# The second sequence's q and k products moved into the prologue of an attention and feed-forward layer, with a reordered first turn

**Profile.** One profiled execution on the slowest core, in us unless ns is written; L12 is line 12 of the kernel. 1 busy time (PEld: TensorE's weight loads), 2 busy tenths in 40 slices (PEclk: granted clock), 3 DMA queues, 4 the chain that ended last, 5 costly groups with the idle time before them and its releaser, 6 DMA issues.

```text
span 342.3 us, 10586 instructions
## 1 busy us (share of the span) xinstructions
PE 312.3 (91%) x4116; PEld 144.8 (42%) x4116; DVE 232.5 (68%) x648; ACT 274.1 (80%) x312; POOL 52.5 (15%) x98
## 2 busy tenths in 40 slices
PE   7977858799998999999999999999998998889997
PEld 7963213144234433543354425442442233223576
DVE  5991596868885797768776887688846573433355
ACT  3326967998988899889988998989889997999511
POOL 7701050041002300050004100410021010200020
PEclk9996998999999999999999999999999999999999
DMA  5353112321215113231404130311221123000000
GB/s 156 109 156 124 32 34 79 114 90 63 66 60 156 35 58 101 63 92 61 123 14 139 61 106 17 124 61 53 70 95 61 33 94 114 13 2 3 33 1 31
DMA packets 21717, 24.77 MB, mean 72 GB/s; under 512 B 2096, under 2 KB 17712, under 8 KB 21680
## 3 DMA queue, kind: packets, MB, share of 16 engines
q1 hardware_dynamic: 20544, 23.06, 21.6%
q10 hardware_dynamic: 1136, 1.21, 1.1%
HBM read 15.36 MB, written 8.65 MB: 70 GB/s over the span
## 4 chain that ended last, share of the span: by engine, by line
PE 57%; ACT 20%; issue 12%; DVE 7%; ACTq 2%; DMA 1%; POOL 0%; POOLq 0%; DVEq 0%
PE oacc L928 24%; ACT probs L772 18%; PE side L855 17%; PE scores L913 8%; PE side L848 4%; PE scores L809 1%; PE scores L1021 1%; ACT osb L736 1%; DMA parts_dram<-parts 1%; DVE qk_c L1107 1%; ACTq L423 1%; ACT th L731 1%; DVE v_c L1107 1%; PE side L1021 1%; DVE ht L1164 0%
## 5 line engine op out<-in xcount | busy, mean ns | idle before, releaser
L772 ACT ACTIVATE probs<-scores 128x1536 f32<-128x1536 f32 (+1 forms) x256 | 248.4, 1025 | 38.0 <-PE scores L913 28.9
L928 PE MATMUL oacc<-probs,vaug 128*32 128x512 f32 x1024 | 138.3, 612 | 6.2 <-ACT osb L736 2.7
L913 PE MATMUL scores<-qst,kst 32*128 32x512 f16 x512 | 51.2, 389 | 13.8 <-ACT probs L772 10.7
L582 POOL TENSOR_SCALAR ve<-mv 128x4 f32<-128x4 f32 (+1 forms) x17 | 4.0, 235 | 230.4 <-DVE v_c L1107 136.2
L913 PEld LDWEIGHTS scores<-qst,kst 32*128 32x128 f16 x512 | 13.1, 91 | 57.2 <-ACT probs L772 44.6
L928 PEld LDWEIGHTS oacc<-probs,vaug 128*32 128x32 f32 x1024 | 20.4, 108 | 39.3 <-ACT probs L772 27.8
L855 PE MATMUL side<-x2T_parts,gu_parts 128*32 128x512 f16 x504 | 33.6, 379 | 0.7 <-DVE x2T_parts L1307 0.4
L1107 DVE SCALAR_TENSOR_TENSOR qk_c<-side,rs,wqkv 128x128 f32<-128x128 f32 x64 | 17.9, 344 | 15.2 <-PE side L855 14.9
L855 PEld LDWEIGHTS side<-wqkv,xT 128*32 128x32 f32 x736 | 21.5, 113 | 15.0 <-issue 13.4
L855 PEld LDWEIGHTS side<-x2T_parts,gu_parts 128*32 128x32 f16 x504 | 14.1, 96 | 29.6 <-issue 18.9
L855 PE MATMUL side<-wqkv,xT 128*32 128x128 f32 x736 | 25.2, 279 | 1.0 <-issue 1.0
(11 more groups left out here) (171 smaller groups left out, 320.1 us busy)
## 6 DMA issues: line engine op xcount, KB each, us to landing
parts_dram<-parts SPq DMA_DIRECT2D x15, 256.0 KB, 2.5
qst<-parts_dram SPq DMA_DIRECT2D x15, 256.0 KB, 2.7
kst<-parts_dram SPq DMA_DIRECT2D x15, 256.0 KB, 3.0
x_in<-in_x SPq DMA_DIRECT2D x8, 256.0 KB, 3.3
x_res<-in_x SPq DMA_DIRECT2D x8, 256.0 KB, 3.5
parts_dram<-parts SPq DMA_DIRECT2D x15, 128.0 KB, 1.9
xT<-in_xT SPq DMA_DIRECT2D x7, 256.0 KB, 3.4
out_dram<-y SPq DMA_DIRECT2D x7, 256.0 KB, 2.1
```

What stands on the lines that cost most here:

```text
L772: act.activation(out, src, ACT.Exp).then_inc(exp_done, 1)
L913: last = pe.matmul(scores[:, j if j < TRIPLE else TRIPLE + u % 2, :], kst[r, g, kt * P:(kt + 1) * P], qst[r, g, :], start=True, stop=True)
L928: last = pe.matmul(oacc[STRIP * j:STRIP * (j + 1), :], vaug[:, kt, NG * g + j, :], probs[:, kt, j, :], start=first, stop=last_of_half)
```

**Timings so far.**

| what | value |
|---|---|
| median of 3 runs | 344.26 us (343.06 to 344.77) |
| profiled execution: its own time | 344.02 us |
| profiled execution: span | 342.3 us, mean granted TensorE clock 0.985 |
| TensorE matmul busy | 312.3 us, 91% |
| ScalarE busy | 274.1 us, 80% |
| VectorE busy | 232.5 us, 68% |
| GpSimd (POOL) busy | 52.5 us, 15% |
| chain that ended last | PE 57%, ACT 20%, issue 12%, DVE 7%, ACT's queue 2%, DMA 1% |
| granted TensorE clock, 20 to 30 us and 30 to 36 us | 0.82 and 0.73 |

**Reference program.**

```python
x = L0_attn_x                                   # (8, 512, 128) f32
h = layernorm(x)
q = headnorm(h @ Wq + bq, q_scale, q_bias)      # (8, 512, 16, 8); so are k and v
probs = softmax(einsum('bqhd,bkhd->bhqk', q, k) * 8 ** -0.5)
x = x + einsum('bhqk,bkhd->bqhd', probs, v).reshape(8, 512, 128) @ Wo + bo
h = layernorm(x)                                # the gated part: weights are integers / 127
gate, up = h @ wg.T, h @ wu.T                   # hidden width 384
return x + (silu(gate) * up) @ wd.T
```

**Patch.**

- `f_q` and `f_k`, the q and k products of the second sequence, go from the first turn into the prologue, behind `a_v`; `a_rq` of the first sequence gets a bank of its own among the score banks. The other side pieces of the first turn move to earlier units, and the numbers of filler products change.
- The second sequence is loaded into `y` without a wait, and its statistics are made early on VectorE.
- The column for the shift rows is made earlier on GpSimd and spread by ScalarE; SyncE stores the rows before loading `x_res` and the third sequence.
- SyncE issues all stores of the first sequence's parts and both loads of the second group; ScalarE keeps only its own copies into `kst`.
- The squares of q and k of the second and third sequence go from ScalarE to VectorE.
- The high f16 parts of the gate and up weights go from GpSimd to ScalarE, the low ones to VectorE at the end of the first turn. VectorE's list of work in the first turn is reordered.

```diff
--- before
+++ after
@@ -60,9 +60,9 @@
 WARM_UP = 7
-WARM_NORM = 25
-WARM_AGAIN = 14
-WARM_FIRST = 4
+WARM_NEXT = 10
+WARM_AGAIN = 11
+WARM_FIRST = 9
 WARM_UNIT = 4
@@ -87,7 +87,7 @@
-FIRST_SIDE = {1: ["f_q"], 2: ["f_k"], 4: ["a_v"], 8: ["a_rq"], 9: ["a_rk"], 10: ["e_q"], 11: ["e_k"], 12: ["c_OT0"]}
+FIRST_SIDE = {1: ["a_v"], 5: ["a_rq"], 6: ["a_rk"], 7: ["e_q"], 8: ["e_k"], 12: ["c_OT0"]}
 BANK.update({"f_q": 0, "f_k": 1})
@@ -96,10 +96,10 @@
 IN_SUMS = ("a_v", 0)
-IN_SCORES = ("a_rk", 0)
-ELSEWHERE = (IN_SUMS, IN_SCORES)
...
-PROLOGUE = [("e_q", -2), ("e_k", -2), ("a_v", -1), ("a_rq", -1), ("a_rk", -1)]
+IN_SCORES = (("a_rq", 0), ("a_rk", 0))
+ELSEWHERE = (IN_SUMS, *IN_SCORES)
...
+PROLOGUE = [("e_q", -2), ("e_k", -2), ("a_v", -1), ("f_q", 0), ("f_k", 0), ("a_rq", -1), ("a_rk", -1)]
...
@@ -389,7 +390,7 @@
             if isinstance(b, int) and (piece, b) in ELSEWHERE:
-                return oacc[:, :] if (piece, b) == IN_SUMS else scores[:, TRIPLE + 1, :]
+                return oacc[:, :] if (piece, b) == IN_SUMS else scores[:, TRIPLE + IN_SCORES.index((piece, b)), :]
             return side[:, BANK[piece], :]
@@ -423,6 +424,8 @@
         def own_store(eng, which, part):
+            if which == 1:
+                eng.wait_ge(part_done, part + 1)
             for w, slot, step, n in PLACES[part]:
@@ -435,6 +438,10 @@
+        def x_of(b):
...
+            return y if isinstance(b, int) and b == 1 else x_in
...
         def load_xT(eng, b):
@@ -448,9 +455,10 @@
-                if not (isinstance(b, int) and b == 0):
+                if not (isinstance(b, int) and b < 2):
                     wait_apart(sp, mv1_done, NT * b, passed)
-                sp.dma_start(x_in[:, :, :], x_t[b, :, :, :]).then_inc(x_loaded, 16)
+                sp.dma_start(x_of(b)[:, :, :], x_t[b, :, :, :])\
+                  .then_inc(second_x_loaded if x_of(b) is y else x_loaded, 16)
@@ -508,17 +516,19 @@
             load_xT(sp, 1)
-            load_res(0)
             sp.wait_ge(shift_filled, 2)
...
                 sp.dma_start(stack[SHIFT_SLOT:P:SLOTS, 0, :], shift_fill[0:STRIP, which, :]).then_inc(group_loaded, 16)
+            load_res(0)
+            load_x(2)
             for part in range(2):
...
             for part in range(2):
-                own_store(sp, 0, part)
-            load_second_group(sp, 0, qst)
-            load_x(2)
+                for which in range(2):
+                    own_store(sp, which, part)
+            for which, stack in ((0, qst), (1, kst)):
+                load_second_group(sp, which, stack)
             sp.wait_ge(flag_ready, 1)
@@ -649,7 +659,7 @@
-            def shift_rows_filled():
+            def shift_column():
@@ -660,13 +670,11 @@
                     .then_inc(shift_step, 1)
-                pool.wait_ge(shift_step, 9)
-                pool.tensor_copy(shift_fill[:, 1, :], shift_col[:, 0:1].broadcast_to((P, S))).then_inc(shift_filled, 1)
             shift_units()
+            shift_column()
             norm_power(0, mv1, ve1, rs1, mv1_done, ve1_done, rs1_done)
             factors_of_scores()
-            shift_rows_filled()
             norm_power(1, mv1, ve1, rs1, mv1_done, ve1_done, rs1_done)
@@ -680,12 +688,6 @@
-            for k, wT in enumerate((wgT, wuT)):
-                pool.wait_ge(wT_copied, k + 1)
-                pool.tensor_copy(gu_parts[:, k, 0, :, :], wT[:, :, :]).then_inc(gu_high, 1)
-                pool.wait_ge(gu_high, k + 1)
-                pool.tensor_tensor(out=gu_parts[:, k, 1, :, :], in0=wT[:, :, :], in1=gu_parts[:, k, 0, :, :],
-                                   op=ALU.subtract).then_inc(gu_low, 1)
             pool.wait_ge(bo2_done, 1)
@@ -722,6 +724,13 @@
                     act.activation(dst[:, :, :], src[:, :, :], ACT.Copy, scale=factor).then_inc(wT_copied, 1)
+                for k, src in enumerate((wg_i, wu_i)):
+                    act.activation(gu_parts[:, k, 0, :, :], src[:, :, :], ACT.Copy, scale=INT_UNIT).then_inc(gu_high, 1)
...
+            def shift_row():
+                act.wait_ge(shift_step, 9)
+                act.activation(shift_fill[:, 1, :], shift_col[:, 0:1].broadcast_to((P, S)), ACT.Copy)\
+                   .then_inc(shift_filled, 1)
@@ -740,23 +749,21 @@
             centred_weights()
+            shift_row()
             square(0, 0)
...
             act.wait_ge(r_filled, 1)
-            act.activation(qk_f[:, 0, :], side[:, BANK["a_rq"], :], ACT.Identity, scale=q_aff[:, 0:1], bias=q_aff[:, 1:2])\
+            own_q = bank_of("a_rq", 0)
+            act.activation(parts[:, 0, 0, :], own_q, ACT.Identity, scale=q_aff[:, 0:1], bias=q_aff[:, 1:2])\
+               .then_inc(own_q_high, 1)
+            act.activation(qk_f[:, 0, :], own_q, ACT.Identity, scale=q_aff[:, 0:1], bias=q_aff[:, 1:2])\
                .then_inc(own_q_affine, 1)
-            act.activation(parts[:, 0, 0, :], side[:, BANK["a_rq"], :], ACT.Identity, scale=q_aff[:, 0:1],
-                           bias=q_aff[:, 1:2]).then_inc(own_q_high, 1)
             act.wait_ge(vc_done, 1)
...
                 own_stack(act, 1, part, kst)
-            for part in range(2):
-                own_store(act, 1, part)
-            load_second_group(act, 1, kst)
-            FIRST_SQUARES_AT = {3: (1, 0), 4: (1, 1), 10: (2, 0), 11: (2, 1)}
             TANH_AT = {8: 0, 10: 1, 11: 2}
@@ -774,8 +781,6 @@
                         copy_o(i, 0)
-                    if phase == "first" and u in FIRST_SQUARES_AT:
-                        square(*FIRST_SQUARES_AT[u])
                     if "b" in PHASES[phase] and u in TANH_AT:
@@ -819,16 +824,18 @@
                     last.then_inc(w_mean_filled, 1)
-                pe.wait_ge(b_repeated, 1)
-                for k in range(3):
-                    last = pe.matmul(oacc[:, k * D:(k + 1) * D], b_rep[:, k, :], head_mean_out[:, :], start=True, stop=True)
-                last.then_inc(b_filled, 1)
                 for n, ks in enumerate(W_KS):
...
                     last.then_inc(w_head_filled, 1)
+                    if n == 0:
+                        pe.wait_ge(b_repeated, 1)
+                        for k in range(3):
+                            last = pe.matmul(oacc[:, k * D:(k + 1) * D], b_rep[:, k, :], head_mean_out[:, :],
+                                             start=True, stop=True)
+                        last.then_inc(b_filled, 1)
@@ -837,8 +844,6 @@
                 for p, b in occupants:
-                    if p == "a_rq" and isinstance(b, int) and b == 0:
-                        pe.wait_ge(own_q_high, 1)
                     done, per_sequence, place = read_out[p[2:]]
@@ -889,6 +894,7 @@
                     if isinstance(b, int) and b == 0 and j == 0:
+                        pe.wait_ge(gu_high, w + 1)
                         pe.wait_ge(gu_low, w + 1)
@@ -949,8 +955,8 @@
                     pe.wait_ge(b_centred, 1)
-                if name == "a_rq":
-                    keep_warm(WARM_NORM, scores[:, 0, 0:P])
+                if name == "f_q":
+                    keep_warm(WARM_NEXT, scores[:, 0, 0:P])
                 piece(name, turn_before, occupant_in_prologue(k))
@@ -1098,7 +1104,13 @@
             def ln1_stats(b):
-                norm_stats(b, x_in, stats1, mv1, lambda: dve.wait_ge(x_loaded, 16 * (b + 1)), stats1_done, mv1_done)
+                def ready():
+                    if x_of(b) is y:
+                        dve.wait_ge(second_x_loaded, 16)
+                        dve.wait_ge(ve1_done, 1)
+                    else:
+                        dve.wait_ge(x_loaded, 16 if isinstance(b, int) and b == 0 else 16 * b)
+                norm_stats(b, x_of(b), stats1, mv1, ready, stats1_done, mv1_done)
@@ -1132,6 +1144,14 @@
                    .then_inc(later_qksq_done, 1)
...
+            def weights_low():
...
+                for k, wT in enumerate((wgT, wuT)):
+                    dve.wait_ge(wT_copied, k + 1)
+                    dve.wait_ge(gu_high, k + 1)
+                    dve.tensor_tensor(out=gu_parts[:, k, 1, :, :], in0=wT[:, :, :], in1=gu_parts[:, k, 0, :, :],
+                                      op=ALU.subtract).then_inc(gu_low, 1)
@@ -1141,10 +1161,7 @@
                 else:
-                    if isinstance(b, int) and b < 3:
-                        dve.wait_ge(qksq_done, 2 * (b + 1))
-                    else:
-                        dve.wait_ge(later_qksq_done, 2 * b - 4)
+                    dve.wait_ge(later_qksq_done, 2 * b)
                     dve.reduce_sum(qk_sum[:, :], qk_sq[:, :, :, :].rearrange("p w t (h d) -> p (w t h) d", d=HD), AX.X)\
@@ -1352,6 +1369,7 @@
             ln1_stats(0)
+            ln1_stats(1)
             score_bound()
@@ -1362,16 +1380,14 @@
             centred_v(0)
-            prepare_small()
             dve.wait_ge(qk_aff_done, 2)
             own_parts()
+            prepare_small()
             sums_v(0)
-            output_bias()
             own_v_rsqrts()
...
             fill_v(0, 0)
-            ln1_stats(1)
```

(21 more changed lines are left out.)

**Forecast.** The prediction counted the first turn in ScalarE units of 1.99 us when uninterrupted, with waits and squares as excess. From 344.3 us it took 2.0 for the start and 6.6 for the first turn: 335.7 us, range 331.5 to 340.5.

**After the run.** The edit saved 2.9% of the run time.

The kernel after took 333.73 us, the median of 4 runs (333.38 to 334.42), against 344.0 us before (343.06 to 344.77, now 4 runs): a ratio of 0.971, 95% interval 0.969 to 0.973, 10.3 us or 3% faster.

The account below looks back on a forecast made before the run.

Parts of the forecast that it names:

- The start, forecast at 2.0 us: Prologue: ScalarE's first exponential comes at about 24.3 us, not 26.49, with SyncE waiting for the stores; worth 2.0 us.
- VectorE's chain would slip by 0.5 us: Prologue: earlier statistics of the second sequence push VectorE's chain back an estimated 0.5 us; dropped small steps about return it.
- The first turn, forecast at 6.6 us: First turn: 41.6 us where 16 units need 31.8; of 9.8 us excess 3.2 is left, so 6.6 us gained.
- The parts that the forecast named: First turn's excess: products ahead of third unit (2.17 idle), transposes' waits (2.65 and what follows), four ScalarE squares of 0.63.
- the excess is the products ahead of the third unit: First turn: products `f_q` and `f_k` ahead of the third unit leave 2.17 us idle, part of the 9.8 us excess.
- The step that put the waits for the heads down to their place in VectorE's list: First turn: transposes wait for heads normed only at 50.2 us (2.65 us and what follows it); these waits go.
- The estimate of VectorE's chain: First turn: VectorE has about 9.5 us of work before heads are normed near 34 us; transposes near 35 just fit.
- what it leaves over: First turn: 3.2 us of the 9.8 us excess over 16 units at 1.99 us is left to remain.
- The pieces behind them, feared to wait for VectorE one by one: First turn: the pieces behind the transposes, now one a unit, each wait for VectorE; 3.2 us of excess left.
- The slower outcome: Prologue and first turn: late xT holds products and transposes, VectorE falls behind, TensorE's clock low: 347 us; chance of slower 0.05.
- The later turns kept their pace: Later turns: they keep their code, the change acting before about 70 us, so they are expected to keep their pace.

**Why the prediction was right, and where it was not.**

The forecast was 335.7 us (331.5 to 340.5); measured were 333.73 us, 10.3 below before.

**The main cause** is that in the first turn TensorE no longer waits for VectorE to norm the second sequence's q and k. ScalarE's idle time in that turn fell from 8.03 to 2.40 us and the turn from 41.6 to 34.4 us (16 units, by the start of the next turn's first exponential). Before, TensorE's transposes waited 2.83 us for the heads, and ScalarE stood idle 2.65, 1.27 and 1.05 us at the tenth to twelfth unit (the last in front of a square that needs a product behind the transposes), 5.0 us in all; after, the transposes find the heads normed 1.7 us ahead, and ScalarE waits 0.42 us at the ninth unit and no more up to the thirteenth. Delaying the heads again, by putting back VectorE's order alone, cost 1.9 us and brought the wait back (1.53 us on TensorE, 2.38 on ScalarE). No single edit carries it: from the kernel before, SyncE's stores alone gave 3.3 us, the weight parts off GpSimd 3.0, and both 6.2. The other 4 us are VectorE's order, the squares and the prologue together; of these only the order and the products' place were tried alone, by undoing them (1.9 and 1.6 us, the products together with the places of the later pieces). The squares, the early statistics and the numbers of filler products were not, so how these 4 us divide stays open.

**The start, forecast at 2.0 us, was 2.10.** ScalarE was held by stores on its own queue, and the first exponential went from 26.49 to 24.39 us. The forecast said that VectorE's chain would slip by 0.5 us and that dropped steps would give it back. It slipped by 1.0 (first q centred at 9.72 us, 8.73 before), because the product it reads ended later, yet the first scores came at 23.95 us, as before. With k's stores given back to ScalarE's queue in the kernel after, it took 334.0 us, 0.3 more and within the spread of the runs: the first exponential was held for 1.1 us, but the third unit, which waits for VectorE, came only 0.3 us later behind the first scores. So the 2.10 us is where the trace shows a gain, not what the queue change is worth in the finished kernel.

**The first turn, forecast at 6.6 us, was 7.2.** The parts that the forecast named did go: idle time by 5.6 us, and 1.6 us that are put down to the squares by subtraction. Two reasons behind it were wrong or missing.

The step "the excess is the products ahead of the third unit" blamed the products' place. With them put back into the turn, in a kernel that is otherwise as after but for the places of the later pieces, the first turn was as short as after (36.23 us for 17 units, 36.29 after), though the kernel took 335.37 us, for which the trace shows 0.5 us in the second turn and no cause for the rest. With only the stores and the loads behind them moved to SyncE in the kernel before, the wait ahead of the third unit fell from 2.17 to 0.47 us, products in place. Before, TensorE had idled 2.59 us behind the first unit while ScalarE was held, and the granted clock then was 0.70 and 0.73 in two stretches of 6 us, partly at the lower level of 1.2 GHz; one product took 1.94 us there and 1.06 at 1.00. The late start had cost this too.

The step that put the waits for the heads down to their place in VectorE's list left GpSimd out. In the trace before, VectorE's steps of 0.26 to 0.36 us took 0.54 to 0.96 while GpSimd made the weight parts; moving those alone shortened the chain from 8.5 to 6.9 us, TensorE's wait from 2.83 to 1.27, and the kernel by 3.0 (some of it an earlier start and shorter waits at the third unit that the move does not explain). The Trainium skill, page "SBUF — State Buffer", section "Who interferes with whom", says that VectorE and GpSimd share a port pair as an exclusive lock, taken by whichever starts first, when VectorE reads two inputs in SBUF beside a GpSimd instruction that reads SBUF, or runs in a two-port mode. The trace agrees: each slowed step ended 0.1 to 0.2 us behind the GpSimd instruction that had begun ahead of it.

**The estimate of VectorE's chain held; what it leaves over was too high.** Forecast were 9.5 us of work, heads near 34 us and transposes near 35; measured were 9.0 us (25.95 to 34.96), 34.96 for both heads and 36.64 for the transposes. The pieces behind them, feared to wait for VectorE one by one, cost 0.42 us; the largest wait left, 1.35 us ahead of the third unit, was not foreseen. The excess was 2.6 us, 3.2 had been left for it.

**The slower outcome did not come about.** The forecast gave 347 us for the case that xT of the second sequence lands late and holds the two products and the first sequence's transposes behind them. Its load was issued at 11.46 us, 1.0 later than before, and the products waited 0.51 us for it; they ran from 14.3 to 16.2 us, ahead of the transposes at 17.1, which waited for VectorE, and the granted clock stayed at 1.00 through the first turn.

**The 2.0 us between forecast and result** are 0.6 from the turn, 0.1 from the start, 0.3 from the median of before (344.0, not 344.3), 0.3 from an ending 0.3 us shorter, and 0.7 because the profiled execution (334.42) is the longest of its four. The later turns kept their pace, as forecast: 252.87 and 252.90 us.

**What to carry to other kernels.**

Follow a wait of the bounding engine back to the chain that it waits for, and ask what runs beside that chain: here work on GpSimd that nothing in the turn waited for stretched a VectorE chain that TensorE and ScalarE waited for. A queue that issues transfers and waits for them held its engine too, and the 2.59 us for which TensorE idled behind it were followed by products at half rate. When several edits relieve one stretch, undo each alone and do each alone: here the first gave 0.3 to 1.9 us and the second 3.0 to 3.3, and neither column says by itself what the whole of 10.3 is made of.

**What the runs showed of the hardware that was not expected.**

A VectorE step with one input was stretched as well: a `TENSOR_SCALAR` of 128x192 f32 took 0.86 us beside a GpSimd subtraction and 0.26 alone. Not every overlap did this: beside GpSimd's root of 128x4 f32 (42.45 to 43.54 us, before) two `TENSOR_SCALAR` steps of VectorE took 0.23 and 0.26 us, as they do alone.

With VectorE's order put back, a wait of 1.53 us on TensorE was followed by about 3 us at half rate in the profiled execution (granted clock 0.72 from 36 to 42 us), whose first turn took 2.8 us more than after. With the weight parts off GpSimd, a wait of 1.27 us was not (1.00 from 42 to 54 us).
